# An AdaLN block with a scan and an expert layer: first pair's routing with its two PSUM banks exchanged, ScalarE's order in slots of two, scatters in four slots and a rest

## The chip, the cores and the metric

The kernel runs on one core of one Trainium2 chip. Its engines are TensorE (PE in the rows, its weight loads PEld), VectorE (DVE), ScalarE (ACT), GpSimd (POOL) and SyncE (SP), which issues most DMAs. The metric is the device time of one execution in microseconds. Everything is float32.

## The reference, cut to what matters

The input x has four batches of 1024 tokens with 128 channels. A layer norm with a modulation gives h. The first half is an attention-like scan over the tokens, in ten levels (distance d = 1, 2, 4 ... 512), the second half a layer of eight experts of which each token takes two.

```python
def _combine(left, right, W):                  # one level of the scan, four lanes of 32 channels
    v = ((left + right) @ W)
    scores = einsum('btld,btmd->btlm', q=left, k=right) * hd ** -0.5
    z = einsum('btlm,btmd->btld', softmax(scores), v)
    return left + rms_norm(z) / (1, 2, 3, 4)   # per lane
q = pscan(x @ W_up.T); Y = q * (x @ W_v.T) @ W_proj.T
x = x + ga * Y
h = layernorm(x) * (1 + cb) + sb
probs = softmax(h @ gate_w); the two best of eight experts, with weights
x = x + gb * sum over the two: weight * (gelu(h @ w1[e]) @ w2[e])
```

## The kernel before, in words

The tokens of a batch stand as 128 partitions x 8 (a tile of 128x1024). The scan is a list of 40 slots, `order`, of one batch and one level each; every engine walks through the same list. Batches 0 and 1 (the first pair) have their ten levels done with slot 28; slots 29 to 39 belong to batches 2 and 3. From slot 31 on the slots alternate strictly between batches 2 and 3 (the code calls them waiting for the neighbour): slot n+1 needs the state that slot n-1 leaves.

What one such slot n does, in order. POOL adds the scaled z of slot n-1 to its left operand (`finish`, two halves, L627), SP copies the shifted rows into `left` by DMA, POOL makes the key differences (L605) and four lane products for slot n+1 (`prod`, L618). PE transposes the sum of both operands by matmuls into the PSUM tile `ps_t` (`both_transposed`, L1002 and L1011), ScalarE evacuates it to `both_t` (L812), PE multiplies by the scan matrix into the PSUM tile `ps_v` (`products`, L1036). VectorE sums the products in two halves (L1354), takes the mean square of the slot before (L1360), makes with ScalarE its inverse root (L870 to L875, L1381 and L1383), scales slot n-1 (L1390), softens the scores (L1372 to L1403 with ScalarE's `expo`, L955) and mixes: three `terms` from `ps_v` (L1414) and an add (L1419), which frees `ps_v`. PE sums the terms in `ps_h` (`add_terms`, L1025), and ScalarE squares that (`square_out`, L880).

`ps_t` and `ps_v` are single tiles of 128x1024 and are handed on by counting semaphores (`t_full`, `t_free`, `v_full`, `v_free`) in an order fixed when the program is built.

Beside the slots runs the first pair's routing, laid out by `put(slot, what, batch)`. For each batch: q times v (`qv`, POOL, L631); `proj`: eight transposes of it into `ps_t` (L982), ScalarE's evacuation to `h_t` (L812), eight products with `w_out` into `ps_v` (L1036), the evacuation `proj_out` to `v_sb` (L899); `residual` and `variance_own` (VectorE, L1437 to L1455), `inverse_root` (ScalarE), `modulate` (VectorE, L1255 to L1263), `shift` (POOL, L637); `gate`: again eight transposes into `ps_t`, `h_t`, eight products of width 8 into `ps_v`, and the evacuation of the logits (L905). Then for the pair: `choose` (VectorE, L1462 to L1483), `count` (two products into `ps_v`, evacuated at L914), `weigh` and `place` (VectorE, L1488 to L1537), and 32 indirect DMAs of POOL that scatter the rows to DRAM (`scatter`, L666), with a small copy (`tag`, L649) ahead of every eight.

After slot 39 comes the tail: q times v, `proj` and `gate` of batches 2 and 3, their routing and 32 scatters, and 39 expert blocks for each pair. The first pair's blocks run between the steps of the second pair's routing, and the loads of their rows wait for the scatters.

Of the kernel before, what the change touches and what calls it, by code (L numbers as in the profile page):

```python
# [30 lines left out]
P = 128  # L31
# [7 lines left out]
def adaln_block(nc, x, W_up, W_v, W_proj, identity, W_scan_raw, gate_w, w1, w2, c, wmod, out):  # L39
    B, T, C = x.shape  # L40
    E, _, F = w1.shape
    J = T // P
# [11 lines left out]
    BLOCKS = 2 * SLOTS + E - 1  # L54
    MOST = 2 * P * J // P
    CHUNK = 4
    WEIGHT_BUFFERS = 4
    WEIGHTS_AHEAD = 3
    CHUNKS = BUFFERS = -(-BLOCKS // CHUNK)
# [27 lines left out]
    with ExitStack() as ctx:  # L87
# [207 lines left out]
        for pair in range(PAIRS):  # L295
            b0, b1 = 2 * pair, 2 * pair + 1
            at = order.index((b1, LEVELS - 1)) + 1
            put(at - 1, "qv", b0)
            if pair < PAIRS - 1:
                put(at, "proj", b0)  # L300
                put(at, "proj_out", b0)
                put(at, "qv", b1)
                put(at + 1, "residual", b0)
                put(at + 1, "variance_own", b0)
                put(at + 1, "inverse_root", b0)
                put(at + 1, "proj", b1)
                put(at + 1, "proj_out", b1)
                put(at + 2, "residual", b1)
                put(at + 2, "variance_own", b1)
                put(at + 2, "inverse_root", b1)  # L310
                put(at + 2, "modulate", b0)
                put(at + 2, "shift", b0)
                put(at + 2, "gate", b0)
                put(at + 3, "modulate", b1)
                put(at + 3, "shift", b1)
                put(at + 3, "gate", b1)
                put(at + 4, "choose", pair)
                put(at + 4, "second_exp", pair)
                put(at + 4, "count", pair)
                placed = at + 5  # L320
# [81 lines left out]


        h_users = [(("h", b), ("q", b)) for b in range(B)]
        t_use[order[0]] = 2 * len(t_use) + T_EARLY
        for n in range(positions):
            if n < STAGES:
                v_use[order[n]] = len(v_use) + V_EARLY
            if n + 1 < STAGES:
                t_use[order[n + 1]] = 2 * len(t_use) + T_EARLY  # L410
            if n == LATE_AT:
                use_for_qv(LATE)
# [370 lines left out]
        def _(act):  # L783
# [103 lines left out]

            def transposed_out(use):

                at = [key for key, _ in h_users].index(use)  # L890
                act.wait_ge(v_full, v_use[h_users[at - 1][1]] + 1)
                evacuate(h_t, use)

            def proj(b):
                transposed_out(("qv", b))
# [21 lines left out]
            def expert_step(pair, i):  # L917
# [20 lines left out]
                if 0 <= i - 2 < BLOCKS:  # L938
# [6 lines left out]
            does = {"proj_out": proj_out, "proj": proj, "squares": lambda b: squares(B + b), "gate": gate_out,  # L945
                    "inverse_root": lambda b: inverse_root(B + b), "second_exp": exponential, "count": count,
                    "step": expert_step}
            both_out(0)
            for n in range(positions):
                late = n < STAGES and waits_for_neighbour(n)  # L950
# [19 lines left out]
                if n >= STAGES:  # L970
                    run_beside(n, does)

        @block.tensor
        def _(pe):
# [157 lines left out]
            def expert_step(pair, i):  # L1132
# [24 lines left out]
                if 0 <= i - 2 < BLOCKS:  # L1157
# [8 lines left out]
                                                start=(f == 0), stop=(f == FC - 1))  # L1166
                    last.then_inc(y_full, 1)

            both_transposed(0)
            for n in range(positions):  # L1170
                if n < STAGES:
                    products(both_t, w_scan[:], order[n], C, order[n])
                if n + 1 < STAGES and not waits_for_neighbour(n + 1):
                    both_transposed(n + 1)
                if n < STAGES:
                    add_terms(n)
                if n + 1 < STAGES and waits_for_neighbour(n + 1):
                    both_transposed(n + 1)
                if n == LATE_AT:
                    pe.wait_ge(h_ready, LATE + 1)  # L1180
                    transposes(q_sb[:, LATE], ("h", LATE))
                    for i in range(8):
                        qv_piece(LATE, i)
                run_beside(n, {"proj": proj, "gate": gate_products, "count": count, "step": expert_step})

        @block.vector
        def _(dve):
# [245 lines left out]

            def residual(b):

                dve.wait_ge(v_free, v_use["proj", b] + 1)
# [19 lines left out]

            def choose(pair):

                dve.wait_ge(v_free, v_use["gate", 2 * pair + 1] + 1)
# [141 lines left out]
```

## Time and profile before

| | |
|---|---|
| median of 3 runs | 904.19 us (900.47, 904.19, 904.94) |
| the profiled execution | 902.69 us, span 900.9 us |
| busy in the span | PE 709.1, DVE 612.4, POOL 665.0, ACT 269.2 us |
| granted TensorE clock, mean | 0.875 |
| scan's last slots and the first pair's routing | about 460 to 691 us |
| tail | about 691 us to the end |

The shares of busy time are means over stages with different limits, so the rows below are read stage by stage: starts and durations of single instructions, and in brackets how long the engine stood idle before one and for whom. The clock is 1.0 at 2.4 GHz and 0.5 at 1.2 GHz; a stretch's number is a mean of the two levels.

### The profile page before, as it was taken

To read this page: it belongs to the slowest core of one execution; us is meant where nothing else is said; L and a number is where in the kernel's file an instruction comes from. 1 tells how busy PE (TensorE), PEld (TensorE's weight loads), DVE (VectorE), ACT (ScalarE), POOL (GpSimd) and SP (SyncE) were. 2 spreads that over 40 slices of the span, in tenths; PEclk is the share of its full clock that TensorE was granted. 3 is DMA by queue.
4 is the path that set the end of the run, shared out by engine and by line. 5 is a ranking of instruction groups with operands and counts; after the bars stand their busy time and mean duration, and the time that the engine had idled before them with its cause. 6 is when DMAs were issued, how large, how long until landed. Compare 5 with 4: busy or idle time off the path is not lost. (4 is left out here: it accounts for less than half of the span.)

```text
span 900.9 us, 12024 instructions
## 1 busy us (share of the span) xinstructions
PE 709.1 (79%) x3910; PEld 534.2 (59%) x3910; DVE 612.4 (68%) x877; ACT 269.2 (30%) x670; POOL 665.0 (74%) x499
## 2 busy tenths in 40 slices
PE   6678998889988888889865667767655699999981
PEld 4567776656556555555444445434333699999971
DVE  6677799999999999999977666876556630000033
ACT  3332322222222222222221211122111546656640
POOL 7887599988898898889883566568885627777761
PEclk9888999989899989999878856777777879999996
DMA  9900011101111111111100000011114237787773
GB/s 273 198 26 24 24 47 47 47 24 48 48 47 34 38 47 47 37 35 47 48 10 14 24 23 24 23 42 42 44 44 112 62 90 204 207 236 224 222 264 151
DMA packets 56515, 73.14 MB, mean 81 GB/s; under 512 B 7156, under 2 KB 32804, under 8 KB 56456
## 3 DMA queue, kind: packets, MB, share of 16 engines
q1 hardware_dynamic: 50728, 62.76, 24.9%
q0 software_dynamic: 4544, 9.38, 2.9%
q8 instruction: 34, 0.56, 0.3%
q10 hardware_dynamic: 1184, 0.24, 0.1%
q14 instruction: 25, 0.20, 0.1%
HBM read 34.72 MB, written 16.66 MB: 57 GB/s over the span
## 5 line engine op out<-in xcount | busy, mean ns | idle before, releaser
L1025 PE MATMUL ps_h<-terms,eye 128*128 128x512 f32 x480 | 255.3, 689 | 92.6 <-DVE terms L1414 92.6
L618 POOL TENSOR_TENSOR prod<-left,keys 128x768 f32<-128x768 f32 x160 | 285.9, 1811 | 18.2 <-DMA left<-ident_row 14.2
L1025 PEld LDWEIGHTS ps_h<-terms,eye 128*128 128x128 f32 x480 | 101.3, 222 | 220.4 <-issue 209.4
L1414 DVE TENSOR_TENSOR terms<-att,ps_v 128x1024 f32<-128x1024 f32 x120 | 138.9, 1212 | 33.4 <-PE ps_v L1036 33.1
L1354 DVE TENSOR_REDUCE score<-prod 128x48 f32<-128x1536 f32 x80 | 137.1, 1745 | 32.3 <-POOL prod L618 32.3
L627 POOL TENSOR_TENSOR q_sb<-left,z 128x512 f32<-128x512 f32 x78 | 97.2, 1268 | 79.0 <-DVE z L1390 78.9
L880 ACT ACTIVATE z_sq<-ps_h 128x512 f32<-128x512 f32 x80 | 47.8, 597 | 295.6 <-PE ps_h L1025 295.6
L679 POOL DMA_INDIRECT back_y<-prod,back_row x78 | 76.6, 982 | 43.0 <-ACT prod L942 23.4
L1542 DVE TENSOR_TENSOR v_sb<-v_sb,q_sb 128x1024 f32<-128x1024 f32 x4 | 4.9, 1224 | 138.4 <-DMA q_sb<-back_y 138.4
L1036 PEld LDWEIGHTS ps_v<-w_scan,both_t 128*128 128x128 f32 x640 | 83.3, 206 | 22.7 <-issue 14.1
L1036 PE MATMUL ps_v<-w_scan,both_t 128*128 128x128 f32 x640 | 85.9, 292 | 7.3 <-ACT counts L914 4.5
L1164 PE MATMUL ps_y<-w_sb,hid_t 128*128 x624 | 85.1, 281 | 3.3 <-ACT prod L942 2.5
L1153 PE MATMUL ps_h<-rows_t,w_now 128*128 128x128 f32 x624 | 84.6, 280 | 3.7 <-DMA w_now<-in_L_ffn_w_dram 3.7
L1164 PEld LDWEIGHTS ps_y<-w_sb,hid_t 128*128 128x128 f32 x624 | 78.0, 196 | 4.2 <-issue 4.2
L1153 PEld LDWEIGHTS ps_h<-rows_t,w_now 128*128 128x128 f32 x624 | 78.2, 197 | 4.0 <-DMA w_now<-in_L_ffn_w_dram 4.0
L666 POOL DMA_INDIRECT sorted_h<-h,row x64 | 63.0, 984 | 19.3 <-issue 16.0
L605 POOL TENSOR_TENSOR keys<-q_sb 128x768 f32<-128x768 f32 x40 | 73.0, 1825 | 4.9
L812 ACT ACTIVATE both_t<-ps_t 128x512 f32<-128x512 f32 x80 | 46.9, 594 | 51.8 <-PE ps_t L1011 35.7
L1002 PE MATMUL ps_t<-eye_and,q_sb 128*128 128x128 f32 x448 | 62.0, 281 | 0.0
L1002 PEld LDWEIGHTS ps_t<-eye_and,q_sb 128*128 128x128 f32 x448 | 55.1, 191 | 6.8 <-issue 5.6
L936 ACT ACTIVATE hid_t<-ps_h 128x512 f32<-128x512 f32 x78 | 46.6, 597 | 39.3 <-PE ps_h L1153 39.3
L1360 DVE TENSOR_REDUCE ps_y<-z_sq 128x32 f32<-128x1024 f32 x40 | 48.9, 1222 | 13.8 <-ACT z_sq L880 13.6
(203 smaller groups left out, 926.6 us busy)
## 6 DMA issues: line engine op xcount, KB each, us to landing
w_now<-in_L_ffn_w_dram SPq DMA_DIRECT2D x78, 256.0 KB
left<-q_sb SPq DMA_DIRECT2D x36, 224.0 KB
prod<-sorted_h SPq DMA_DIRECT2D x18, 260.0 KB, 3.8
sorted_h<-terms SPq DMA_DIRECT2D x2, 1300.0 KB, 20.4
sorted_h<-terms SPq DMA_DIRECT2D x2, 1235.0 KB, 18.5
x_sb<-in_L_attn_x_dram SPq DMA_DIRECT2D x4, 512.0 KB, 6.4
v_sb<-back_y SPq DMA_DIRECT2D x4, 512.0 KB, 4.3
q_sb<-back_y SPq DMA_DIRECT2D x4, 512.0 KB, 5.9
```

The costliest lines, as they stand in the source:

```text
L605: tt(keys[:], q4[:, :, 1:LANES, :], q4[:, :, 0:1, :].to_broadcast([P, J, KEYS, HD]), ALU.subtract).then_inc(keys_ready, 1)
L618: tt(prod[:, n % 2, :, l], l4[:, :, l:l + 1, :].to_broadcast([P, J, KEYS, HD]), keys[:], ALU.mult).then_inc(pool_prod, 1)
L627: tt(q_sb[:, b, at], left[:, n % LEFTS, at], z[:, n % 2, at], ALU.add).then_inc(ready, 1)
L666: nc.gpsimd.indirect_dma_start(out=sorted_h[pair], out_offset=bass.IndirectOffsetOnAxis(ap=row[:, pair, k, i:i + 1], axis=0), in_=h2[:, i, ...
L679: nc.gpsimd.indirect_dma_start(out=back_y[pair], out_offset=bass.IndirectOffsetOnAxis(ap=back_row[:, buf, k:k + 1], axis=0), in_=rows_sb[: ...
L1002: last = nc.tensor.matmul(into, q_sb[:, b, j], eye_and[:, level - 3], start=j == slots[0], stop=False)
L1025: last = nc.tensor.matmul(ps_h[:, half], eye[:], terms[:, half * J // 2:(half + 1) * J // 2, :, m], start=(m == 0), stop=(m == KEYS - 1))
L1036: last = nc.tensor.matmul(ps_v[:, j * width:(j + 1) * width], src_t[:, j * P:(j + 1) * P], rhs, start=True, stop=True)
L1153: last = nc.tensor.matmul(ps_h[:, h % 2, f * P:(f + 1) * P], w1_now[:, h % WEIGHT_BUFFERS, f * P:(f + 1) * P], rows_t[:, h % 2], start=Tru ...
L1164: last = nc.tensor.matmul(ps_y[:, 1, 0:C], hid_t[:, y % 2, f], w2_sb[:, bass.ds(e, 1), f, :].rearrange("p a c -> p (a c)"), start=(f == 0) ...
L1354: nc.vector.tensor_reduce(score[:, n % 2, :, lanes, 1:], prod[:, n % 2, :, lanes], AX, ALU.add).then_inc(summed, 1)
L1414: last = tt(terms[:, :, :, m], att[:, s, :, :, m:m + 1].to_broadcast([P, J, LANES, HD]), v4[:, :, 1 + m:2 + m].to_broadcast([P, J, LANES, ...
```

## The change: two banks exchanged, two orders rewritten

For the first pair alone, the transposes of `proj` and `gate` go into `ps_v` (`turn`), are evacuated to `h_t` by one instruction of 128x1024 instead of two of 128x512, and the products with `w_out` and `gate` go into `ps_t` (`apply`), one slot later. On PE a `turn` stands behind the slot's `add_terms`, an `apply` behind the slot's `products`. ScalarE does in slot n, behind the slot's exponentials and roots, first what belongs to an `apply`, `inverse_root` and `second_exp`, then the slot's squares, then a `turn`'s evacuation and `count`, and then `both_t` of the next slot. `choose` and `count` move from slot 33 to 34, `weigh` and `place` from 34 to 35. The scatters, which stood in slots 35 to 39 as 6, 6, 7, 7 and 6, stand in slots 36 to 39 as 5 each, and the last 12 behind `finish` in slot 39.

```diff
-                put(at, "proj", b0)
-                put(at, "proj_out", b0)
+                put(at, "turn", "qv", b0)
                 put(at, "qv", b1)
+                put(at + 1, "apply", "proj", b0)
                 put(at + 1, "residual", b0)
                 put(at + 1, "variance_own", b0)
-                put(at + 1, "inverse_root", b0)
-                put(at + 1, "proj", b1)
-                put(at + 1, "proj_out", b1)
+                put(at + 1, "turn", "qv", b1)
+                put(at + 2, "apply", "proj", b1)
+                put(at + 2, "inverse_root", b0)
+                put(at + 2, "modulate", b0)
+                put(at + 2, "shift", b0)
...
+                put(at + 3, "turn", "h2", b0)
...
+                put(at + 4, "apply", "gate", b0)
+                put(at + 4, "turn", "h2", b1)
+                put(at + 5, "apply", "gate", b1)
+                put(at + 5, "choose", pair)
+                put(at + 5, "count", pair)
+                placed = at + 6
+                put(placed, "second_exp", pair)
                 put(placed, "weigh", pair)
                 put(placed, "place", pair)
-                for n, (start, end) in enumerate(((0, 6), (6, 12), (12, 19), (19, 26), (26, 2 * SLOTS))):
-                    put(placed + 1 + n, "scatter_early", pair, start, end)
+                for n in range(placed + 1, STAGES):
+                    put(n, "scatter_early", pair, (n - placed - 1) * SCATTERS, (n - placed) * SCATTERS)
+                put(STAGES - 1, "scatter", pair, (STAGES - 1 - placed) * SCATTERS, 2 * SLOTS)
...
+            def turn_out(what, b):
+                h_t_free(("turn", what, b))
+                act.wait_ge(v_full, v_use["turn", what, b] + 1)
+                nc.scalar.activation(h_t[:], ps_v[:], ACT.Copy).then_inc(v_free, 1)
...
+            ahead = {"apply": apply_out, "inverse_root": does["inverse_root"], "second_exp": exponential}
+            behind = {"turn": turn_out, "count": count}
...
-                if n <= STAGES:
-                    run_beside(n - 1, does)
+                if n >= STAGES:
+                    run_beside(n, does)
+                    continue
+                run_beside(n, ahead)
                 if n + 1 < STAGES and not waits_for_neighbour(n + 1):
                     both_out(n + 1)
-                if n < STAGES:
                     square_out(n)
-                if n + 1 < STAGES and waits_for_neighbour(n + 1):
-                    both_out(n + 1)
+                    run_beside(n, behind)
+                else:
+                    square_out(n)
+                    run_beside(n, behind)
+                    if n + 1 < STAGES:
+                        both_out(n + 1)
...
+            def apply(what, b):
+
+                pe.wait_ge(v_free, v_use["turn", TURNED[what], b] + 1)
+                pe.wait_ge(t_free, t_use["apply", what, b])
...
+            for n in range(STAGES):
+                products(both_t, w_scan[:], order[n], C, order[n])
+                run_beside(n, {"apply": apply})
                 if n + 1 < STAGES and not waits_for_neighbour(n + 1):
                     both_transposed(n + 1)
-                if n < STAGES:
-                    add_terms(n)
+                add_terms(n)
+                run_beside(n, {"turn": turn, "count": count})
                 if n + 1 < STAGES and waits_for_neighbour(n + 1):
                     both_transposed(n + 1)
```

PE, slots 29 to 30, before: the transposes of q times v of batch 0 into `ps_t`, then the products with `w_out` into `ps_v`, then slot 30's products with `w_scan` into `ps_v`.

```order
L1025 MATMUL ps_h<-terms,eye 128x512 x6
L982 MATMUL ps_t<-eye,q_sb 128x128 x8
L1036 MATMUL ps_v<-w_out,h_t 128x128 x8
L1036 MATMUL ps_v<-w_scan,both_t 128x128 x8
L1025 MATMUL ps_h<-terms,eye 128x512 x6
```

The same place on PE after the change (L1072 is `add_terms`, L1222 `turn`, L1083 the scan's products, L1233 `apply`).

```order
L1072 MATMUL ps_h<-terms,eye 128x512 x6
L1222 MATMUL ps_v<-eye,q_sb 128x128 x8
L1083 MATMUL ps_v<-w_scan,both_t 128x128 x8
L1233 MATMUL ps_t<-w_out,h_t 128x128 x8
L1072 MATMUL ps_h<-terms,eye 128x512 x6
L1222 MATMUL ps_v<-eye,q_sb 128x128 x8
```

The products with `w_out` now stand behind the scan's products of slot 30 and no longer ahead of them; the next batch's transposes stand right behind `add_terms`, ahead of the next slot's `both_transposed`.

POOL from slot 38 to the tail, before: four lane products, a scatter of slot 39, `finish` of slot 38, and batch 2's q times v (L631).

```order
L605 TENSOR_TENSOR keys<-q_sb 128x768
L618 TENSOR_TENSOR prod<-left,keys 128x8x96 x4
L666 DMA sorted_h<-h,row 4992x130 x6
L627 TENSOR_TENSOR q_sb<-left,z 128x512 x2
L631 TENSOR_TENSOR q_sb<-q_sb,v_sb 128x1024
```

The same place on POOL after the change (L687 is the scatter, L648 `finish`, L652 batch 2's q times v).

```order
L626 TENSOR_TENSOR keys<-q_sb 128x768
L639 TENSOR_TENSOR prod<-left,keys 128x8x96 x4
L687 DMA sorted_h<-h,row 4992x130 x5
L648 TENSOR_TENSOR q_sb<-left,z 128x512 x2
L670 COPY h<-tags 128x8x2
L687 DMA sorted_h<-h,row 4992x130 x12
L652 TENSOR_TENSOR q_sb<-q_sb,v_sb 128x1024
```

Twelve scatters and a tag now stand between slot 38's `finish` and batch 2's q times v.

## Rows read from the trace of the kernel before

**Rows 1.** Who waited for whom, 460 to 600 us: total, times, longest.
```profile
DVE terms L1414 <- PE ps_v L1036: 33.1, 5, 7.7
PE ps_v L1036 <- ACT h_t L812: 19.2, 4, 9.2
```

**Rows 2.** Timeline, slots 29 to 32: start, duration, engine, line [idle before <-whom].
```profile
468.38 1.22 DVE L1390 TENSOR_TENSOR z<-ps_h,root 128x1024 f32<-128x1024 f32 x1
...
494.60 1.22 DVE L1390 TENSOR_TENSOR z<-ps_h,root 128x1024 f32<-128x1024 f32 x1
...
504.68 3.48 DVE L1414 TENSOR_TENSOR terms<-att,ps_v 128x1024 f32<-128x1024 f32 x3 [6.99 <-PE ps_v L1036]
...
518.69 1.75 DVE L1354 TENSOR_REDUCE score<-prod 128x48 f32<-128x1536 f32 x1
...
521.84 0.20 ACT L870 ACTIVATE ln_arg<-ps_y 128x32 f32<-128x32 f32 x1 [7.10 <-DVE ps_y L1365]
...
523.82 1.22 DVE L1390 TENSOR_TENSOR z<-ps_h,root 128x1024 f32<-128x1024 f32 x1
```

**Rows 3.** Timeline, slots 35 and 36: POOL's loop, VectorE's answer, first scatter of slot 36.
```profile
598.88 2.50 POOL L627 TENSOR_TENSOR q_sb<-left,z 128x512 f32<-128x512 f32 x2
...
604.51 7.12 POOL L618 TENSOR_TENSOR prod<-left,keys 128x768 f32<-128x768 f32 x4 [1.24 <-DMA left<-ident_row]
...
611.66 1.75 DVE L1354 TENSOR_REDUCE score<-prod 128x48 f32<-128x1536 f32 x1 [0.43 <-POOL prod L618]
...
611.77 1.02 POOL L666 DMA_INDIRECT sorted_h<-h,row  x1
...
613.78 1.22 DVE L1390 TENSOR_TENSOR z<-ps_h,root 128x1024 f32<-128x1024 f32 x1
...
616.90 3.48 DVE L1414 TENSOR_TENSOR terms<-att,ps_v 128x1024 f32<-128x1024 f32 x3
...
619.20 2.51 POOL L627 TENSOR_TENSOR q_sb<-left,z 128x512 f32<-128x512 f32 x2
```

**Rows 4.** Timeline, slot 38: finish and lane products at the last level.
```profile
663.22 2.50 POOL L627 TENSOR_TENSOR q_sb<-left,z 128x512 f32<-128x512 f32 x2
...
669.35 7.05 POOL L618 TENSOR_TENSOR prod<-left,keys 128x768 f32<-128x768 f32 x4 [1.75 <-DMA left<-ident_row]
```

**Rows 5.** Timeline of VectorE: first and last of choose, first and last of weigh and place.
```profile
562.54 0.28 DVE L1462 TENSOR_REDUCE top<-logit 128x16 f32<-128x128 f32 x1
...
566.34 0.29 DVE L1483 TENSOR_TENSOR chosen<-choice 128x128 f32<-128x128 f32 x1
...
582.74 1.18 DVE L1488 TENSOR_SCALAR second<-second 128x16 f32<-128x16 f32 x1
...
589.78 0.18 DVE L1537 CAST row<-row_f 128x32 int32<-128x32 f32 x1
```

**Rows 6.** Timeline, end of the scan and start of the tail.
```profile
684.05 2.50 POOL L627 TENSOR_TENSOR q_sb<-left,z 128x512 f32<-128x512 f32 x2
...
686.63 2.34 POOL L631 TENSOR_TENSOR q_sb<-q_sb,v_sb 128x1024 f32<-128x1024 f32 x1
...
691.23 1.04 PE L982 MATMUL ps_t<-eye,q_sb 128*128 128x128 f32 x8
...
700.51 3.05 PE L1036 MATMUL ps_v<-w_out,h_t 128*128 128x128 f32 x16
```

**Rows 7.** Timeline of PE and ScalarE: add_terms in slots 31 and 36, last evacuation for slot 37.
```profile
506.05 5.41 PE L1025 MATMUL ps_h<-terms,eye 128*128 128x512 f32 x12 [1.48 <-DVE terms L1414]
...
618.27 8.31 PE L1025 MATMUL ps_h<-terms,eye 128*128 128x512 f32 x12 [6.53 <-DVE terms L1414]
...
629.42 0.60 ACT L812 ACTIVATE both_t<-ps_t 128x512 f32<-128x512 f32 x1 [0.84 <-PE ps_t L1011]
```

**Rows 8.** Stretches: window, length, busy PE, PEld, DVE, ACT, POOL, granted clock, DMA share, GB/s.
```profile
600.00:691.00 91.00, 59.12 (x204) 33.33 (x203) 52.62 (x67) 13.84 (x33) 75.31 (x59) 0.75 0.19 54
750.00:901.00 151.00, 126.11 (x1106) 124.89 (x1104) 14.61 (x12) 75.26 (x210) 97.95 (x103) 0.93 0.71 219
```

More of the change, by code:

```diff
@@ L56, in adaln_block @@
     CHUNK = 4
+    SCATTERS = 5
     WEIGHT_BUFFERS = 4
@@ L404, in adaln_block, with use_for_turns, use_for_applies @@
         h_users = [(("h", b), ("q", b)) for b in range(B)]
+        TURNED = {"proj": "qv", "gate": "h2"}
+        def use_for_turns(n):
+            for kind, *of in beside.get(n, ()):
+                if kind == "turn":
+                    v_use["turn", *of] = len(v_use) + V_EARLY
+                if kind == "count":
+                    v_use["count", of[0]] = len(v_use) + V_EARLY
+        def use_for_applies(n):
+            for kind, *of in beside.get(n, ()):
+                if kind == "apply":
+                    t_use["apply", *of] = 2 * len(t_use) + T_EARLY
+                    h_users.append((("turn", TURNED[of[0]], of[1]), ("apply", *of)))
         t_use[order[0]] = 2 * len(t_use) + T_EARLY
@@ L408, in adaln_block @@
                 v_use[order[n]] = len(v_use) + V_EARLY
[L409 to L412, printed above, removed]
+                use_for_applies(n)
+                if n + 1 < STAGES:
+                    t_use[order[n + 1]] = 2 * len(t_use) + T_EARLY
+                use_for_turns(n)
+                if n == LATE_AT:
+                    use_for_qv(LATE)
+                continue
             for kind, *of in beside.get(n, ()):
@@ L888, in transposed_out, with h_t_free, apply_out @@
             def transposed_out(use):
-                at = [key for key, _ in h_users].index(use)
-                act.wait_ge(v_full, v_use[h_users[at - 1][1]] + 1)
+                h_t_free(use)
                 evacuate(h_t, use)
+            def h_t_free(use):
+                reader = h_users[[key for key, _ in h_users].index(use) - 1][1]
+                if reader in v_use:
+                    act.wait_ge(v_full, v_use[reader] + 1)
+                else:
+                    act.wait_ge(t_full, t_use[reader] + 2)
+            def turn_out(what, b):
+                h_t_free(("turn", what, b))
+                act.wait_ge(v_full, v_use["turn", what, b] + 1)
+                nc.scalar.activation(h_t[:], ps_v[:], ACT.Copy).then_inc(v_free, 1)
+            def apply_out(what, b):
+                act.wait_ge(t_full, t_use["apply", what, b] + 2)
+                if what == "proj":
+                    nc.scalar.activation(v_sb[:, b].rearrange("p j c -> p (j c)"), ps_t[:], ACT.Copy).then_inc(t_free, 2)
+                else:
+                    at = slice(b % 2 * J, (b % 2 + 1) * J)
+                    nc.scalar.activation(logit[:, 0, at].rearrange("p j e -> p (j e)"), ps_t[:, 0:J * E],
+                                         ACT.Copy).then_inc(t_free, 2)
             def proj(b):
@@ L969, in _ @@
                     v_out(LATE)
-                if n >= STAGES:
-                    run_beside(n, does)
         @block.tensor
@@ L1167, in expert_step, with turn @@
                     last.then_inc(y_full, 1)
+            def turn(what, b):
+                pe.wait_ge((qv_ready if what == "qv" else h2_ready)[b], 1)
+                pe.wait_ge(v_free, v_use["turn", what, b])
+                for j in range(J):
+                    src = q_sb[:, b, j] if what == "qv" else h2[:, b % 2 * J + j, 0:C]
+                    last = nc.tensor.transpose(ps_v[:, j * P:(j + 1) * P], src, eye[:])
+                last.then_inc(v_full, 1)
+            def apply(what, b):
+                pe.wait_ge(v_free, v_use["turn", TURNED[what], b] + 1)
+                pe.wait_ge(t_free, t_use["apply", what, b])
+                if what == "proj":
+                    pe.wait_ge(w_out_ready, 1)
+                rhs, width = (w_out[:, b], C) if what == "proj" else (gate[:], E)
+                for j in range(J):
+                    last = nc.tensor.matmul(ps_t[:, j * width:(j + 1) * width], h_t[:, j * P:(j + 1) * P], rhs,
+                                            start=True, stop=True)
+                last.then_inc(t_full, 2)
             both_transposed(0)
-            for n in range(positions):
-                if n < STAGES:
-                    products(both_t, w_scan[:], order[n], C, order[n])
+            for n in range(STAGES):
+                products(both_t, w_scan[:], order[n], C, order[n])
+                run_beside(n, {"apply": apply})
                 if n + 1 < STAGES and not waits_for_neighbour(n + 1):
                     both_transposed(n + 1)
-                if n < STAGES:
-                    add_terms(n)
+                add_terms(n)
+                run_beside(n, {"turn": turn, "count": count})
                 if n + 1 < STAGES and waits_for_neighbour(n + 1):
@@ L1183, in _ @@
                         qv_piece(LATE, i)
+            for n in range(STAGES, positions):
                 run_beside(n, {"proj": proj, "gate": gate_products, "count": count, "step": expert_step})
@@ L1434, in residual @@
             def residual(b):
-                dve.wait_ge(v_free, v_use["proj", b] + 1)
+                if b < 2:
+                    dve.wait_ge(t_free, t_use["apply", "proj", b] + 2)
+                else:
+                    dve.wait_ge(v_free, v_use["proj", b] + 1)
                 k = step(tt(x_sb[:, b], x_sb[:, b], v_sb[:, b], ALU.add))
@@ L1457, in choose @@
             def choose(pair):
-                dve.wait_ge(v_free, v_use["gate", 2 * pair + 1] + 1)
+                if pair == 0:
+                    dve.wait_ge(t_free, t_use["apply", "gate", 1] + 2)
+                else:
+                    dve.wait_ge(v_free, v_use["gate", 2 * pair + 1] + 1)
                 for r in range(2):
```

13 lines of the change are left out of this document (4 added, 9 removed).

## The prediction

> **What bounds the kernel now.** I read the list of waits first, for the stretch in which the first pair's routing runs beside the scan. VectorE waits there five times for PE's products in `ps_v`, 33.1 us in all, and PE in turn waits for ScalarE's `h_t`, 19.2 us in four [rows 1]. The reader is to see a chain: slot 30's mix needs `ps_v`, and ahead of the scan's products PE has those with `w_out`, which need `h_t`, which ScalarE makes only behind its exponential and roots. Then I read the timeline for what follows such a wait: in slot 31 VectorE stands 6.99 us before the mix, and everything behind it, the routing's own VectorE work and the scaling, moves with it; scaling to scaling takes 29.2 us there (494.60 to 523.82) [rows 2]. Third, the later slots, which have no such wait: POOL's `finish` at 598.88, lane products from 604.51 to 611.63, second sum at 611.66, scaling at 613.78, and `finish` could follow at 615.1. It comes at 619.20, since six scatters stand before it from 611.77 on [rows 3]. So there POOL sets the pace: 5.6 to the products (6.1 at the last level [rows 4]), 7.1 for them, 2.15 to the scaling, 1.3 to `finish`: 16.2 us a slot without scatters, 16.7 with the longer gap. One scatter costs 7.43 / 6 = 1.24.
>
> **The change, part by part.** I follow the scan from slot 30 to the tail's first PE work, with the durations of before.
>
> Slot 30. Its wait is one of the five, 6.6 on average. With the transposes in `ps_v` and the evacuation right behind the squares, the scan's products no longer stand behind those with `w_out`. Scaling of slot 30 at 494.60 - 6.6 = 488.0. Its price below and above: nothing gained if the new evacuation comes as late as the old one, 7.7 if the longest wait was here.
>
> Slot 31 had 29.2 with 6.99 of waiting. `modulate` moves ahead of `residual` here, the same VectorE work in another order. 22.2: scaling of slot 31 at 510.2.
>
> Slot 32. VectorE needs less than POOL's loop (the mix, a second `modulate` and the sums), so the gain is not the whole wait: POOL's 16.7, at the longer gap. 526.9. Slot 33 has no VectorE routing left, since `choose` has moved on: 16.2, at 543.1. What is late there is POOL, no longer PE.
>
> Slot 34 has `choose`: 3.1 from scaling to mix, 3.5 + 1.2 for mix and add [rows 3], 4.1 for `choose` (562.54 to 566.63) [rows 5], 5.1 from first sum to scaling [rows 2]. 17.0, at 560.1.
>
> Slot 35 has `weigh` and `place`, 7.2 (582.74 to 589.96) [rows 5]: 3.1 + 4.7 + 7.2 puts their end at 575.1. Before, six scatters and two tags followed, and `finish` came 8.9 after `place` (598.88 less 589.96) [rows 3, 5]; five make it 7.7. `finish` of slot 35 at 582.8.
>
> Slots 37 to 39 then have five scatters each. From `finish` to `finish`: 5.6 + 7.1 + 0.15 + 6.2 = 19.1, then with the longer gap 19.5, and 19.7 for the one with a tag (taken at 0.2, like the small copy of 0.18 in [rows 5]). `finish` of slot 38 at 641.1, where it stood at 684.05 [rows 6]: 43 us earlier.
>
> The rest gives part back. Twelve scatters and a tag, 15.1 us, now stand on POOL between that `finish` (2.5 long) and q times v of batch 2 (2.34). In the kernel before PE took this product up at 691.23, some 2.3 after POOL had it [rows 6], because `add_terms` of slot 39 ended only then. Now 641.1 + 2.5 + 15.1 + 2.3 = 661.0, and `add_terms` of slot 39 is over by about 650 (lane products end near 634.8, scaling 637.0, mix 640.1, 1.4 to `add_terms` and 8.3 for it). Behind the waiting transposes on PE stand `proj` of batch 3 and the first expert blocks, so all of the tail waits. The loads of the first pair's rows wait for the twelfth scatter too, but the blocks are behind two `proj`, of which the second's products alone take 3.05 [rows 6], as before; loads hide there. Gain at the tail's start: 691.2 - 661.0 = 30.2.
>
> New waits. In slots 32 and 33 a `turn` (1.0 like the transposes at 691.23 [rows 6]) and its evacuation stand between `add_terms` and `both_transposed` of the next slot, and ScalarE reaches the roots of the slot only behind both `both_t` halves. Counted from a mix: 1.4 to `add_terms`, its length, 1.0 for the `turn`, 3.4 to the end of `both_t` (626.58 to 630.02), five small instructions of about 0.2 (as at 521.84 [rows 2]), 1.2, and 3.1 to the next mix. With `add_terms` at 5.41 that is 15.5, under POOL's loop; at 8.31 it is 18.4, over it by 1.7 in slot 32 and 2.2 in slot 33 [rows 7]. `count` waits for `choose` ahead of `both_transposed` in slot 34: at most some 0.8. So 0 to 4.7; I take 3, nearer to the longer row, which is the later one. An `apply` stands behind the scan's products, where PE stood idle 6.5 before `add_terms` [rows 7]; 3.05 fits in, and if it did not the rival below has its price.
>
> Whether `add_terms` takes 5.41 or 8.31 is the clock's: the late slots have a mean of 0.75, between the levels of 2.4 and 1.2 GHz, at 59 us of PE work in 91 [rows 8]. The Trainium skill (TensorE: Matmul & The Clock Gate, Part 1) says that the lower level is the default and sustained activity releases it; by that, the same matmuls in shorter slots would bring the upper level and a gain of 30, while the lower one leaves 25. No row of the kernel before shows slots of 16 us with this work.
>
> **Sum.** 30 less 3: 27 us. The trace's own execution took 902.69 (span 900.9), which gives about 876; the median of the runs shown is 904.19, 1.5 above it, and on that the forecast is 877.
>
> **The rivals.**
>
> *The exchange uncovers its own work.* `turn`, its evacuation and `apply` fall on the path in four slots. For: the roots on ScalarE are now behind `both_t`, and PE's queue is in order. Against: PE's idle time of 6.5. Price: 1.0 + 1.2 (two halves of 0.60 [rows 7]) + 3.05 in four slots is 21 us; less the 3 already counted it takes 18 from the 27. With half of it 886, with all 895; with the matmuls at the lower level too about 900.
>
> *All of it pays.* `add_terms` at 5.41, and the tail's first `proj`, whose `h_t` no longer waits for the last slot's roots, and batch 3's product, ready long before PE asks for it, give 3 more: 33 us, 871.
>
> *Slower: the tail runs at the lower clock.* PE now stands idle for about 11 us (650 to 661) ahead of the tail. The tail is PE's: 126 us busy of 151 at a clock of 0.93 [rows 8]. If the idle stretch, or loads that come otherwise against the blocks, left it at 1.2 GHz, its 126 us would grow as `add_terms` does, by 8.31 / 5.41 = 1.54, some 68 us: it decides from two fifths of the blocks on, where the 27 are used up. Half of them: 904 - 27 + 34 = 911. Against: once the blocks run they follow each other closely, and they came to 0.93 before from slots of 0.75. The page named above, by its rule that activity releases the clock, speaks against it as well.
>
> **How the numbers follow.** The forecast, with its own range of 871 to 885: 0.68. Work uncovered, 885 to 902: 0.18. All of it pays, below 871: 0.07. Slower: 0.07. A change of this kernel's time of 0.5%, 4.5 us, is what a measurement can tell from none. Faster by more than that has the forecast, the third case and most of the second, 0.88; the same 0.05; slower 0.07. For 8 in 10 the range reaches from 868 to 892: the unknown clock takes 5 us of it, the uncovered work the rest.
>
> **What would show it.** Right: VectorE's waits for `ps_v` in slots 30 to 34 fall from 33.1 to under 6; `finish` of slot 38 near 641 to 645; five scatters between lane products and `finish` in four slots; PE idle from about 650 to 661 or a few us later, then the transposes of batch 2 right behind POOL's q times v. Wrong: waits of the same size that stay before the mix or move to the scaling (ScalarE's roots behind `both_t`); PE's transposes of batch 2 later than about 672; or a tail from there to the end that is longer than the 210 us of before, by clock or by loads.

## The result, and the profile after

The changed kernel takes 896.27 us (median of seven runs, 894.69 to 898.41), beside it the kernel before 902.52 (also seven): a ratio of 0.993, 95% interval 0.9911 to 0.9949. So it is faster, by 6 us and not by the 27 forecast, and it lies above the forecast's range. The profiled execution took 894.69 with a span of 892.9, against 902.69 and 900.9 before: 8.0 us less.

First the busy times on the profile's page. VectorE ran the same 877 instructions as before, but was busy 636.1 us with them in place of 612.4. Work that was only moved has become 23.7 us longer.

```profile
PE 696.7 (78%) x3910; PEld 525.5 (59%) x3910; DVE 636.1 (71%) x877; ACT 269.0 (30%) x666; POOL 668.9 (75%) x499
```

The waits that the change was read to remove are gone. The page's group of the mix (`terms`, busy and mean, then idle time ahead) has 0.4 us of idle time in the whole execution, where five waits had 33.1 [rows 1]. The list of waits for 460 to 600 us (in all, times, longest) names none of `ps_v` ahead of the mix. What has stayed is GpSimd's wait for the scaled z ahead of `finish`, shown below first before and then after the change. VectorE is as late as it was, but now with almost no idle time to show for it.

```profile
L1483 DVE TENSOR_TENSOR terms<-att,ps_v 128x1024 f32<-128x1024 f32 x120 | 138.9, 1212 | 0.4
```

```profile
POOL q_sb L627 <- DVE z L1390: 36.1, 5, 12.7
```

```profile
POOL q_sb L648 <- DVE z L1459: 38.3, 6, 10.2
```

Next the milestones of the forecast, from the timeline of the changed kernel (start, duration, engine, line, and in brackets the idle time before and for whom): the scalings of slots 30 to 34, the end of `place`, `finish` of slots 35 and 38, q times v and PE's first transposes of the tail.

```profile
486.87 1.22 DVE L1459 TENSOR_TENSOR z<-ps_h,root 128x1024 f32<-128x1024 f32 x1
...
516.01 1.22 DVE L1459 TENSOR_TENSOR z<-ps_h,root 128x1024 f32<-128x1024 f32 x1
...
537.99 1.22 DVE L1459 TENSOR_TENSOR z<-ps_h,root 128x1024 f32<-128x1024 f32 x1
...
556.12 1.22 DVE L1459 TENSOR_TENSOR z<-ps_h,root 128x1024 f32<-128x1024 f32 x1
...
579.12 1.22 DVE L1459 TENSOR_TENSOR z<-ps_h,root 128x1024 f32<-128x1024 f32 x1
...
596.84 0.18 DVE L1612 CAST row<-row_f 128x32 int32<-128x32 f32 x1
...
604.67 2.49 POOL L648 TENSOR_TENSOR q_sb<-left,z 128x512 f32<-128x512 f32 x2
...
662.87 2.50 POOL L648 TENSOR_TENSOR q_sb<-left,z 128x512 f32<-128x512 f32 x2
...
681.50 2.35 POOL L652 TENSOR_TENSOR q_sb<-q_sb,v_sb 128x1024 f32<-128x1024 f32 x1
...
683.90 1.97 PE L1029 MATMUL ps_t<-eye,q_sb 128*128 128x128 f32 x8 [12.98 <-POOL q_sb L652]
```

| stretch | forecast | measured | longer by |
|---|---|---|---|
| to the scaling of slot 30 | 488.0 | 486.87 | -1.1 |
| slot 31 | 22.2 | 29.1 | 6.9 |
| slot 32 | 16.7 | 22.0 | 5.3 |
| slot 33 | 16.2 | 18.1 | 1.9 |
| slot 34 | 17.0 | 23.0 | 6.0 |
| slot 35, to the end of `place` | 15.0 | 17.9 | 2.9 |
| `place` to `finish` of slot 35 | 7.7 | 7.65 | 0 |
| three rounds of five scatters | 58.3 | 58.2 | -0.1 |
| `finish` of slot 38 to the transposes | 19.9 | 21.0 | 1.1 |

Together 22.9 us: PE's transposes of batch 2 stand at 683.90 and not at 661.0. Of these the forecast had allowed 3. The first row is not a gain of the change alone: this profile stood 1.7 us earlier already at the scaling of slot 29 (466.68 for 468.38; the seven later runs with the same code up to there had 467.67 to 469.55), and slot 30 itself became 6.0 us shorter (20.2 for 26.2) where 6.6 was forecast. The tail behind them is as long as before (683.90 to 892.9, 209 us, against 691.23 to 900.9 [rows 6]).

Slot 31 shows what happened. First the changed kernel: the mix without a wait, GpSimd's four lane products (`prod`, 7.08 us), and beside them `modulate` (it starts at L1324); the last two rows are the end of the variance and the next sum.

```profile
490.00 3.48 DVE L1483 TENSOR_TENSOR terms<-att,ps_v 128x1024 f32<-128x1024 f32 x3
...
494.41 7.08 POOL L639 TENSOR_TENSOR prod<-left,keys 128x768 f32<-128x768 f32 x4 [1.86 <-DMA left<-ident_row]
494.65 1.58 DVE L1324 TENSOR_TENSOR stat<-stat 128x8 f32<-128x8 f32 x1
496.27 1.72 DVE L1326 SCALAR_TENSOR_TENSOR stat<-stat 128x8 f32<-128x8 f32 x1
498.02 1.73 DVE L1328 SCALAR_TENSOR_TENSOR stat<-stat 128x8 f32<-128x8 f32 x1
499.79 2.79 DVE L1330 TENSOR_TENSOR v_sb<-v_sb,stat 128x1024 f32<-128x1024 f32 x1
...
510.81 0.17 DVE L1527 TENSOR_SCALAR stat<-stat 128x8 f32<-128x8 f32 x1
510.89 1.75 DVE L1423 TENSOR_REDUCE score<-prod 128x48 f32<-128x1536 f32 x1
```

Then the same work in the kernel before: its lane products ran from 502.10 on, most of them inside VectorE's wait for the mix (6.99 us, up to 504.68 [rows 2]), and `modulate` came when GpSimd was idle.

```profile
502.10 7.08 POOL L618 TENSOR_TENSOR prod<-left,keys 128x768 f32<-128x768 f32 x4 [1.83 <-DMA left<-ident_row]
...
509.34 1.22 DVE L1437 TENSOR_TENSOR x_sb<-x_sb,v_sb 128x1024 f32<-128x1024 f32 x1
...
515.69 0.16 DVE L1255 TENSOR_TENSOR stat<-stat 128x8 f32<-128x8 f32 x1
515.89 0.17 DVE L1257 SCALAR_TENSOR_TENSOR stat<-stat 128x8 f32<-128x8 f32 x1
516.09 0.17 DVE L1259 SCALAR_TENSOR_TENSOR stat<-stat 128x8 f32<-128x8 f32 x1
516.29 1.22 DVE L1261 TENSOR_TENSOR v_sb<-v_sb,stat 128x1024 f32<-128x1024 f32 x1
```

A product of eight numbers per partition took 0.16 us and now takes 1.58. From the first routing instruction to the next sum it was 9.35 us (509.34 to 518.69 [rows 2]) and is 16.24 (494.65 to 510.89): 6.9 more, all of what slot 31 lost against the forecast. About 6.1 of it lie in the four rows of `modulate` shown. The wait had not been idle time only; it had kept VectorE off while GpSimd multiplied.

### The profile page after: what moved, and what is told of

It is laid out like the page before. It is cut to its first block and busy times, and to the rows that moved or that the text cites. A ratio compares the mean times of both kernels' runs of the same rounds, so it can differ in the third digit from the quotient of the medians.

```text
span 892.9 us, 12024 instructions
## 1 busy us (share of the span) xinstructions
PE 696.7 (78%) x3910; PEld 525.5 (59%) x3910; DVE 636.1 (71%) x877; ACT 269.0 (30%) x666; POOL 668.9 (75%) x499
## 5 line engine op out<-in xcount | busy, mean ns | idle before, releaser
L1072 PE MATMUL ps_h<-terms,eye 128*128 128x512 f32 x480 | 253.5, 685 | 117.0 <-DVE terms L1483 117.0
L1072 PEld LDWEIGHTS ps_h<-terms,eye 128*128 128x128 f32 x480 | 100.9, 221 | 242.8 <-issue 231.8
L648 POOL TENSOR_TENSOR q_sb<-left,z 128x512 f32<-128x512 f32 x78 | 97.2, 1268 | 78.4 <-DVE z L1459 78.3
L1200 PE MATMUL ps_h<-rows_t,w_now 128*128 128x128 f32 x624 | 87.6, 286 | 3.2 <-DMA w_now<-in_L_ffn_w_dram 3.2
L1083 PEld LDWEIGHTS ps_v<-w_scan,both_t 128*128 128x128 f32 x640 | 76.8, 192 | 16.0 <-issue 14.1
L1200 PEld LDWEIGHTS ps_h<-rows_t,w_now 128*128 128x128 f32 x624 | 81.0, 203 | 3.4 <-DMA w_now<-in_L_ffn_w_dram 3.4
L1083 PE MATMUL ps_v<-w_scan,both_t 128*128 128x128 f32 x640 | 79.0, 277 | 1.2 <-ACT h_t L925 1.2
L687 POOL DMA_INDIRECT sorted_h<-h,row x64 | 63.5, 992 | 19.3 <-issue 16.0
```

What stands on the lines that cost most here:

```text
L648: tt(q_sb[:, b, at], left[:, n % LEFTS, at], z[:, n % 2, at], ALU.add).then_inc(ready, 1)
L687: nc.gpsimd.indirect_dma_start(out=sorted_h[pair], out_offset=bass.IndirectOffsetOnAxis(ap=row[:, pair, k, i:i + 1], axis=0), in_=h2[:, i, ...
L1072: last = nc.tensor.matmul(ps_h[:, half], eye[:], terms[:, half * J // 2:(half + 1) * J // 2, :, m], start=(m == 0), stop=(m == KEYS - 1))
L1083: last = nc.tensor.matmul(ps_v[:, j * width:(j + 1) * width], src_t[:, j * P:(j + 1) * P], rhs, start=True, stop=True)
L1200: last = nc.tensor.matmul(ps_h[:, h % 2, f * P:(f + 1) * P], w1_now[:, h % WEIGHT_BUFFERS, f * P:(f + 1) * P], rows_t[:, h % 2], start=Tru ...
```

## The experiments

Theory A: VectorE's instructions with two inputs in SBUF, and some with one, cannot run beside GpSimd's products, and each is held until a product of GpSimd ends. Rival B: the order of ScalarE, whose roots now stand behind `both_t`, holds the slots. No run takes that order back by itself; what it costs is read from the changed kernel's rows below. Rival C: the twelve scatters ahead of q times v eat the gain.

**The two engines by themselves.** A kernel of its own: six VectorE instructions of one kind, alone or beside six GpSimd multiplies of 128x768 (the size of a lane product) or memsets, run once.

```diff
+        PHASES = [("small", None), ("small", "mult"), ("reduce", "mult"), ("psum", "mult"), ("wide", "mult"),
+                  ("scalar", "mult"), ("small", "memset"), ("wide", None), ("psum", None)]
```

> A kernel of its own, nothing of the reference is computed (the outputs are zeros and sums). Nine stretches of six VectorE instructions, each after the one before; in most of them GpSimd has six multiplies of 128x768, both inputs in SBUF, about 1.8 us each, beside them. Theory A (VectorE's instructions with two inputs in SBUF stand still until the GpSimd instruction that is running ends): six 128x8 multiplies take 0.16 us each alone, and 1.5 to 1.9 each beside GpSimd's multiplies, one passing at each end of a GpSimd instruction; a wide add (128x512, two SBUF inputs) is stretched by up to 1.8 too; tensor_reduce, an add with one input from PSUM and a tensor_scalar of 128x8 stay within 0.1 of their time alone, or, for tensor_scalar, wait as the 1.18 of the kernel before suggests; beside GpSimd's memsets, which read nothing, the 128x8 multiplies stay at 0.16. Theory B (the long instructions of the changed kernel come from its order or from DMA traffic, not from GpSimd): all stretches show the same durations with and without GpSimd.

Groups of its VectorE instructions (count, busy us, mean ns, idle before), phase by phase: the 128x8 product alone and beside multiplies, the reduction beside multiplies, the 128x512 sum with one input in PSUM beside multiplies, the 128x512 sum with both in SBUF, the one-input `tensor_scalar`, the 128x8 product beside memsets, and the 128x512 sum with both in SBUF alone. The third row is GpSimd's, beside the second.

```profile
L92 DVE TENSOR_TENSOR stat<-stat 128x8 f32<-128x8 f32 x6 | 1.0, 167 | 0.2
...
L92 DVE TENSOR_TENSOR stat<-stat 128x8 f32<-128x8 f32 x6 | 10.4, 1736 | 0.3
...
L68 POOL TENSOR_TENSOR prod<-left,keys 128x768 f32<-128x768 f32 x6 | 10.6, 1799 | 2.4 <-DVE stat L92 2.4
...
L94 DVE TENSOR_REDUCE stat<-x_sb 128x8 f32<-128x1024 f32 x6 | 7.3, 1220 | 0.3
...
L96 DVE TENSOR_TENSOR res<-ps,x_sb 128x512 f32<-128x512 f32 x6 | 4.1, 691 | 3.3 <-POOL prod L68 3.2
...
L99 DVE TENSOR_TENSOR res<-x_sb 128x512 f32<-128x512 f32 x6 | 11.6, 1926 | 6.6 <-POOL prod L68 6.4
...
L102 DVE TENSOR_SCALAR stat<-stat 128x8 f32<-128x8 f32 x6 | 8.8, 1464 | 1.9 <-POOL prod L68 1.7
...
L92 DVE TENSOR_TENSOR stat<-stat 128x8 f32<-128x8 f32 x6 | 1.0, 166 | 1.9 <-POOL prod L68 1.8
...
L99 DVE TENSOR_TENSOR res<-x_sb 128x512 f32<-128x512 f32 x6 | 4.2, 692 | 3.2 <-POOL prod L70 3.1
```

A 128x8 product goes from 167 ns to 1736, close to the 1799 of one GpSimd multiply, and stays at 166 beside memsets. The 128x512 sum with both inputs in SBUF goes from 692 to 1926. The reduction (1220, as in the kernel) and the sum with an input in PSUM (691; 692 alone) feel nothing. This is what the changed kernel shows: the sums, which are reductions, and the mix, which reads PSUM, kept 1.75 and 3.48 us, while `modulate` and its like stretched. The Trainium skill (SBUF — State Buffer, Who interferes with whom) says it as a rule: a VectorE instruction with two SBUF inputs contends with a GpSimd instruction that reads SBUF, not with one that only writes it; the ports that the two share are an exclusive lock, in which the order of issue decides who waits; and on this chip a reduction never contends. All of these agree with the rows here.

**Hold GpSimd: products only behind the routing's VectorE work.** GpSimd waits, ahead of the next slot's lane products, for the variance in slot 31, for `modulate` in slot 32 and for `choose` in slot 34.

```diff
+            at = order.index((1, LEVELS - 1)) + 1
+            HELD = {at + 2: (var_ready, B + 2), at + 3: (scaled2_ready[1], 1), at + 5: (chosen_ready, 1)}
...
+                        if n in HELD:
+                            pool.wait_ge(*HELD[n])
                         products(n + 1, range(LANES))
```

> The changed kernel, with GpSimd's lane products of slots 32, 33 and 35 held until VectorE has done the routing work of the slot before (var_ready, scaled2_ready, chosen_ready). Theory A: VectorE's routing work shrinks from 17.2 to 9.4 us in slot 31, from 9.1 to 3.0 in slot 32 and from 8.5 to 4.1 in slot 34, while the products start 10, 3 and 5 us later than they did; scaling of slot 31 to slot 34 comes 4 to 6 us earlier in all, and the kernel is 3 to 7 us faster than the changed one (ratio to before about 0.987). Theory B: the durations stay, each hold only delays the products, and the kernel is 12 to 18 us slower than the changed one (ratio about 1.01).

888.01 us, ratio 0.984 (0.9817 to 0.9863). From its timeline, slot 31 again: `modulate`'s first four instructions and the held products. The last row, from its page, has VectorE's busy time.

```profile
496.53 0.16 DVE L1328 TENSOR_TENSOR stat<-stat 128x8 f32<-128x8 f32 x1
496.73 0.17 DVE L1330 SCALAR_TENSOR_TENSOR stat<-stat 128x8 f32<-128x8 f32 x1
496.93 0.17 DVE L1332 SCALAR_TENSOR_TENSOR stat<-stat 128x8 f32<-128x8 f32 x1
497.13 1.23 DVE L1334 TENSOR_TENSOR v_sb<-v_sb,stat 128x1024 f32<-128x1024 f32 x1
...
506.06 7.01 POOL L639 TENSOR_TENSOR prod<-left,keys 128x768 f32<-128x768 f32 x4 [11.63 <-DVE stat L1531]
```

```profile
PE 694.5 (79%) x3910; PEld 520.2 (59%) x3910; DVE 617.6 (70%) x877; ACT 268.9 (30%) x666; POOL 666.8 (75%) x499
```

The durations are back, 18.5 of the 23.7 us of VectorE's time too, and the kernel is 8.3 us faster than the changed one (3 to 7 were expected) although GpSimd now stands 11.6 us in slot 31. `weigh` and `place` in slot 35, which were not held, still take 10.0 us (582.51 to 592.53) for 7.2 before. Together with the kernel of its own, that settles the cause of the long instructions as the meeting of the two engines. It also shows why not all comes back: slot 31 takes 26.5 us here (488.75 to 515.22), since work that cannot run side by side runs in a row. The forecast's 22.2 had the routing and the lane products at full speed at once, which the rows here never show. In the profiles 5.0 of the gain stand at PE's transposes of batch 2 (678.91). From the scaling of slot 30, which in this profile came 1.9 later (488.75 for 486.87), it is 6.9. The rest is in the tail, where the first 71 us have a granted clock of 0.90 here and of 0.82 in the changed kernel; whether that belongs to the edit was not followed further.

**q times v first.** In the changed kernel batch 2's q times v is issued ahead of the last twelve scatters.

```diff
-                put(STAGES - 1, "scatter", pair, (STAGES - 1 - placed) * SCATTERS, 2 * SLOTS)
+                put(STAGES - 1, "scatter_rest", pair, (STAGES - 1 - placed) * SCATTERS, 2 * SLOTS)
...
                                "inverse_power": inverse_power, "modulate_pool": modulate_pool})
+                run_beside(n, {"scatter_rest": scatter})
```

> The changed kernel, with batch 2's q times v ahead of the last 12 scatters on GpSimd, not behind them. If the tail's start hangs on that product alone: PE's transposes of batch 2 at about 671.5 (end of add_terms of slot 39) instead of 683.9, and up to 12 us faster than the changed kernel (ratio to before 0.98). If the loads of the first pair's rows, which wait for the last scatter, or GpSimd's inverse power behind the scatters take over: those come 2.4 us later than now, first expert block at about 692 to 694 as now, and the gain is 0 to 4 (ratio 0.989 to 0.993).

885.49 us, ratio 0.9803 (0.9774 to 0.9832): 10.8 us faster than the changed kernel, with runs that spread from 879.79 to 887.37. The transposes come at 672.94 and no longer at 683.90. The first expert block (L1193) gains nothing: it waits 8.99 for its rows and starts at 692.80, against 692.63 in the changed kernel. What gains is batch 2's and batch 3's own chain: GpSimd's inverse power of batch 2 comes at 688.44 for 696.59, and PE's transposes of batch 3's h at 709.75 for 718.38. So what the path waited for was q times v, by its place in GpSimd's queue, and the chain that starts at it. Both expectations were right in part: the gain is that of the first, and the first block's time that of the second.

```profile
692.80 0.47 PE L1193 MATMUL ps_y<-eye,prod 128*128 128x128 f32 x1 [8.99 <-DMA prod<-sorted_h]
```

**Scatters alone.** The kernel before, with four scatters in each of slots 35 to 39 and twelve ahead of q times v.

```diff
-                for n, (start, end) in enumerate(((0, 6), (6, 12), (12, 19), (19, 26), (26, 2 * SLOTS))):
-                    put(placed + 1 + n, "scatter_early", pair, start, end)
+                for n in range(5):
+                    put(placed + 1 + n, "scatter_early", pair, 4 * n, 4 * n + 4)
+                put(STAGES - 1, "scatter", pair, 20, 2 * SLOTS)
```

> The kernel before, banks, orders and slots as they were, with its scatters as 4 in each of five slots (35 to 39) and 12 behind finish of slot 39, ahead of batch 2's q times v. The prediction's working: 12 scatters leave the slots, 1.24 to 1.29 us each, some 15 us less before finish of slot 38 where all of them stood on the path, and 15 us plus a tag come ahead of q times v, of which about 2.3 are hidden: between 2 us slower and 3 us faster than before. If what scatters cost in the slots was hidden in part, it is up to 6 us slower. If the last twelve cost nothing because something else starts the tail, 12 us faster.

899.66 us, ratio 0.9971 (0.9952 to 0.999): by the ratio some 2.6 us faster (by the medians 3.5). In the profiles `finish` of slot 38 comes 16.4 earlier than before (667.69 for 684.05), and PE's transposes of batch 2 only 3.2 (688.05 for 691.23). Moving twelve scatters behind the slots, ahead of q times v, pays back most of what it takes out of them.

**All in the slots.** The changed kernel with eight scatters in each of slots 36 to 39, and no rest.

```diff
-    SCATTERS = 5
+    SCATTERS = 8
...
-                put(STAGES - 1, "scatter", pair, (STAGES - 1 - placed) * SCATTERS, 2 * SLOTS)
```

> The changed kernel with 8 scatters in each of slots 36 to 39 and none behind the last finish. The banks' exchange and the orders are as changed, only the scatters differ. finish of slot 38 comes 12 scatters later, 15.4 us, at about 678; q times v follows it at once, and PE has it by 683 instead of 683.9, when add_terms of slot 39 is also over. By the theory that the twelve held scatters cost what they save: within 3 us of the changed kernel (ratio to before 0.990 to 0.996). By the rival that a scatter in a slot costs less than its 1.28 us, since VectorE's roots and the scaling run beside it: 4 or more us faster than the changed kernel (under 0.989).

897.84 us, ratio 0.9948 (0.9928 to 0.9968), level with the changed kernel's 0.993. The exchange with ScalarE's order and the routing's later slots thus gives some 5 us with no rest of scatters at all, and the rest as placed adds nothing that these intervals tell.

**Both edits.** GpSimd held and q times v first.

> The two edits together: GpSimd's lane products held for VectorE's routing in three slots, and batch 2's q times v ahead of the last 12 scatters. If they are independent (the hold acts before finish of slot 38, the order behind it): 8 and 11 us under the changed kernel add up, ratio to before about 0.972. If the gain of the order was there only because the scan was late, or if the loads behind the last scatter already set the tail's start: 0.980 to 0.984, no better than the better of the two. The wait of PE for the loaded rows ahead of the first expert block stays at about 9 us in both.

877.18 us, ratio 0.9712 (0.9698 to 0.9725). The two gains add: 8.3 and 10.8 make 19.1, and this is 19.1 under the changed kernel. That they match to a tenth is chance, since the runs behind each median spread over 2 to 8 us. It is faster than both kernels. That its time is the one that the forecast named has no meaning; the forecast had no such edits.

**Six, four and three scatters with both edits.** `SCATTERS` is 6, 4 or 3, so that 8, 16 or 20 scatters stand behind q times v.

```diff
-    SCATTERS = 5
+    SCATTERS = 6
```

> As the two together, with six scatters in each of four slots and 8 in the rest, not five and 12. Four more scatters at 1.28 us stand before finish of slots 35 to 38, 5 us later; the last scatter is out as late as before, since every one of them is on GpSimd either way, and the loads that wait for it come at the same time. So the transposes of batch 2 are 5 us later and the first expert block at the same time: within 2 us of the two together if the loads set the tail's start, 5 us slower if batch 2's own chain does.

> The version with both edits (GpSimd's products held in three slots, batch 2's q times v first), with four scatters in each of slots 35 to 38 in place of five and sixteen behind q times v. If batch 2's own chain sets the tail's start: one scatter fewer in three scattering slots and one less ahead of q times v behind slot 38, at 1.28 us, so 4 to 5 us faster than with five (872 to 873). If GpSimd's queue behind q times v (sixteen scatters, some 20 us, ahead of the inverse power and the loads of the first expert block) has become what the tail waits for: no faster, 877 to 881, with PE's transposes of batch 2 still some 5 us earlier.

> The same with three scatters in each of slots 35 to 38 and twenty behind q times v. If batch 2's own chain still sets it: 8 to 10 us faster than with five (867 to 869). If the loads behind twenty scatters (some 25 us) set it: slower than with four, 877 to 884, the first expert block's matmuls waiting over 12 us for a load.

Six: 883.57 us, 0.9783 (0.9769 to 0.9797). Four: 876.98, 0.9716 (0.97 to 0.9733). Three: 882.83, 0.9781 (0.9765 to 0.9798). Four is level with five, where a gain of 4 to 5 us was one of the two expectations; with four, PE's transposes of batch 2 came 1.3 us earlier than with five (663.34 for 664.66), not the 5 expected. Three is slower, by the price of the other. The timelines, for five, six and three in this order: GpSimd's inverse power of batch 2 (L709), which stands behind the scatters, and for five and three PE's first expert block (L1197).

```profile
679.29 2.52 POOL L709 TENSOR_TENSOR stat<-stat,minus_half 128x8 f32<-128x8 f32 x1 [0.50 <-DVE stat L1323]
...
683.34 0.47 PE L1197 MATMUL ps_y<-eye,prod 128*128 128x128 f32 x1 [7.83 <-DMA prod<-sorted_h]
```

```profile
686.09 2.52 POOL L709 TENSOR_TENSOR stat<-stat,minus_half 128x8 f32<-128x8 f32 x1 [5.49 <-DVE stat L1323]
```

```profile
684.44 1.69 POOL L709 TENSOR_TENSOR stat<-stat,minus_half 128x8 f32<-128x8 f32 x1
...
688.77 0.48 PE L1197 MATMUL ps_y<-eye,prod 128*128 128x128 f32 x1 [16.43 <-DMA prod<-sorted_h]
```

With six, GpSimd is through with its scatters and waits 5.49 us for batch 2's variance: the scan was kept too long. With three it comes straight from the scatters, and PE waits 16.43 us for rows that they bring: too many were left. With five the two arrive within 0.5 us of each other. So of three to six scatters a slot four and five are best, and there moving a scatter from one chain only lengthens the other.

## Why the prediction was wrong

*What failed* is the step "`modulate` moves ahead of `residual` here, the same VectorE work in another order. 22.2". The work was the same, its time was not. Its durations had been read where GpSimd stood still, and were added up beside lane products that the removed wait had kept apart from them. The same step was made for slot 32 ("VectorE needs less than POOL's loop"), for `choose` in slot 34 at 4.1 and for `weigh` and `place` at 7.2. Measured: in slot 31 6.9 us more, which made it 29.1 and not 22.2; `modulate` in slot 32 9.1 us (523.79 to 532.86) for 3.0, which made VectorE and not GpSimd the limit of that slot; `choose` 8.5 for 4.1; `weigh` and `place` 10.1 for 7.2. In the table above these four slots were longer by 6.9, 5.3, 4.4 (of slot 34's 6.0) and 2.9: 19.5 of its 22.9 us. Once the lane products end, the instructions that are left of `choose` and `place` have their old lengths. Two rows of the timeline, one of `choose` and one of `place`, each beside the lane products:

```profile
565.00 1.78 DVE L1545 TENSOR_TENSOR is_top<-is_top,early_first 128x128 f32<-128x128 f32 x1
...
589.55 2.09 DVE L1572 TENSOR_TENSOR_SCAN run_total<-counts,none 128x128 f32<-128x128 f32 x1
```

The forecast's own sign of being wrong, transposes later than about 672, came with them (683.90).

One row of before had carried the hint: `weigh`'s first instruction, 128x16, at 1.18 us, where the last one, a cast of 128x32, has 0.18 [rows 5]. A plainer one, in the same trace, was not taken up: beside the lane products of slot 30 `residual`'s first instruction took twice its 1.22 us of slot 31 (509.34, shown above).

```profile
481.93 2.41 DVE L1437 TENSOR_TENSOR x_sb<-x_sb,v_sb 128x1024 f32<-128x1024 f32 x1
```

*The new waits* were put at 0 to 4.7, taken as 3; they came to 3.9. The rows have them in slot 33 (1.23 for the squares, which stand behind an `add_terms` of 8.33 us there, and 1.07 for ScalarE's roots) and in slot 34 (1.56 for the roots, behind the long `choose` and `count`), where the forecast had slots 32 and 33 and under 1 in slot 34. With this the table closes: slot 33's 1.9 lies within its 2.3, slot 34's 6.0 is 4.4 of `choose` and 1.56.

```profile
551.48 1.23 DVE L1429 TENSOR_REDUCE ps_y<-z_sq 128x32 f32<-128x1024 f32 x1 [1.23 <-ACT z_sq L901]
...
555.66 0.20 DVE L1450 SCALAR_TENSOR_TENSOR ps_y<-newton,ps_y 128x32 f32<-128x32 f32 x1 [1.07 <-ACT newton L896]
...
578.66 0.20 DVE L1450 SCALAR_TENSOR_TENSOR ps_y<-newton,ps_y 128x32 f32<-128x32 f32 x1 [1.56 <-ACT newton L896]
```

*What held.* The scaling of slot 30 within 1.1 us, though in part because the profile was early; the waits for `ps_v`; the three rounds of five scatters, 58.2 for 58.3; the twelve scatters on the path, with PE idle for 12.98 where some 11 were expected; a tail of unchanged length. The single scatter was 1.24 in the forecast and about 1.28 where several follow each other, which with one longer makes up the last 1.1 of the table.

*The rivals.* "The exchange uncovers its own work" has at 895 the number that came, but not its mechanism: what was uncovered was not `turn`, its evacuation or `apply`, beyond their share of the 3.9. Of ScalarE's order no more than that is visible, and holding GpSimd back, which touches none of those, gave 8.3 us. That the time came out at this rival's price is chance. "Slower" did not come: the stretches from the two profiles (window, length, busy time of PE, PEld, DVE, ACT and POOL, granted clock) have a clock of 0.81 in the late slots for 0.75 before [rows 8]. In the tail it is 0.88, with PE busy 175.9 us, where the kernel before has 0.90 and 173.1 us (691 to 901). So the tail ran at a slightly lower clock and was still not longer.

```profile
604.00:681.00 77.00, 43.96 (x156) 25.06 (x156) 48.42 (x62) 12.05 (x30) 64.41 (x53) 0.81 0.15 44
681.50:893.00 211.50, 175.88 (x1426) 172.92 (x1426) 39.71 (x61) 103.53 (x273) 123.17 (x124) 0.88 0.62 187
```

The range failed with the sum: its ends were the clock and ScalarE's order, and no end of it let a moved instruction change its own duration.

## What to carry to other kernels

A duration from a profile holds for what ran beside it: before an instruction is moved, look in the timeline at what the other engines do in the place it goes to, GpSimd above all if the instruction reads two SBUF operands on VectorE. A wait may be keeping two engines apart, and taking it away gives back less than its length. And a queue in order is to be read past the moved part: in the changed kernel the one product behind twelve scatters was worth 10.8 us, more than the change as a whole had gained.

## What the runs showed of the hardware that was not expected

Of 128x8 products one passed for about each GpSimd multiply, small as they are: 1736 ns beside multiplies of 1799. An instruction with one SBUF input was held too (`tensor_scalar` of 128x8: 1464 ns on the mean, 172 at the least), and in the changed kernel a copy of 128x8 took 1.59 us (0.17 before). The hold goes both ways: beside the 128x512 sums the multiplies themselves took 2182 ns on the mean of seven in place of 1799, and beside slot 30's routing in the changed kernel the four lane products took 9.07 us for 7.08.

```profile
L68 POOL TENSOR_TENSOR prod<-left,keys 128x768 f32<-128x768 f32 x7 | 15.1, 2182 | 0.1
```

In the profile such a hold is no idle time of the held engine and has no releaser. It is a longer instruction, and shows only when one form's duration is compared between two places.
